# The two halves of each image added by DMA within SBUF

## The chip, the cores and the metric

The program runs on the 8 NeuronCores of one Trainium2 chip. Each core has TensorE (PE, matrix multiplication into PSUM), VectorE (DVE), ScalarE (ACT), GpSimd (POOL), SyncE (SP, which here only issues DMAs) and 16 DMA engines; the engines run beside each other and meet at semaphores. The metric is the device time in microseconds of the slowest core. All cores run the same program on their own data, without messages between them.

## The reference

The input x holds 32 images of 128 channels by 48 x 48 pixels (N = 2304). Two residual blocks follow each other:

```python
x = x + _L0_conv_ref(_gn(x), ...)
x = x + _L1_conv_ref(_gn(x), ...)

def _gn(v, G=32, eps=1e-05):
    g = v.reshape(B_, G, C_ // G, H_, W_)
    m = jnp.mean(g, axis=(2, 3, 4), keepdims=True)
    s = jnp.var(g, axis=(2, 3, 4), keepdims=True)
    return ((g - m) / jnp.sqrt(s + eps)).reshape(v.shape)
```

The first block is a convolution whose 3 x 3 kernel is made for each image from its channel means and from maxima over 16 x 16 patches, with a 1 x 1 convolution (128 to 32 channels) ahead of it and one (32 to 128) behind it. The second is a landmark attention with 8 heads of 16 and 64 landmarks, an iterated pseudo-inverse and a residual convolution of 33 taps. The pseudo-inverse starts from a scale that is a maximum over all 32 images; so each core does the first block and the landmark part of all 32 images, and the attention itself for the last four in its order, which are its own.

What the change touches is the mean of each image: `_gn(x)` needs, for each channel, the sum and the sum of squares over the 2304 pixels; the sums of the four channels of a group are then joined by a small matmul.

## The kernel before

The program has three phases one after the other: the convolution phase (all 32 images, up to about 345 us), the pseudo-inverse, and the attention of the core's four images. The change lies in the convolution phase.

There the instructions of every engine are written out in rounds t = -3 to 34. In a round, several images are at different stages: image t+3 is loaded and its half sum, squares and patch maxima are taken, image t+2 gets its statistics and its kernel, image t+1 is convolved, image t gets its residual, and images t-1 to t-3 their landmark sums, scores and softmax. Every engine runs its own list in order and waits on semaphores; nothing reorders the work at run time.

The names: X is a ring of five images in SBUF (XRING), loaded by SP (`load`, line 226; from image 5 on it waits for the residual of the image that lay in that place). `hx` is one buffer of 128 x 1152 for the half sum: first half of an image plus its second half. POOL writes it (`image_half`, line 254). ScalarE then sums it along the free dimension with a Copy that has an accumulator (`image_mean`, line 532), which gives the mean in `st`; its semaphore `x_mean` also says that hx may be written again. ScalarE takes the squares from X directly (`image_square`, line 527).

From the mean the round goes on: PE `group_stats` (line 741), VectorE `statistics` (lines 357 to 374; line 364 gives the variance v2), POOL `rstd` (line 272, the power -1/2), VectorE `scale` (line 390 gives wcs, the scaled 1 x 1 weights, and line 395 xl, the landmarks), then PE with the kernel and the convolution of the next round. POOL's list in a round t is: spread the keys of image t-3 (line 281, waits for ScalarE's copy of queries and keys, line 571), long sum of image t-1 (line 261, waits for its residual), power (272), waits for wcs and xl, second sum (267), half sum of image t+3 (254), softmax factors (287). VectorE's residual (line 351, four a round) releases the load of a later image into the ring.

Of the kernel before, what the change touches and what calls it, by code (L numbers as in the profile page):

```python
# [7 lines left out]
ALU = mybir.AluOpType  # L8
# [5 lines left out]
B, C, HH, WW = 32, 128, 48, 48  # L14
N = HH * WW
# [24 lines left out]
XRING = 5  # L40
# [37 lines left out]
def build(nc, x, tables, weights, skew, consts, out):  # L78

    with ExitStack() as whole:  # L80
# [37 lines left out]
        pm3, m3 = sb(whole, "pm3", [128, PAIRS, NCH]), sb(whole, "m3", [128, PAIRS])  # L118

        phase_conv(nc, locals())  # L120


# [9 lines left out]
def phase_conv(nc, g):  # L132
# [8 lines left out]
    with ExitStack() as ph:  # L141
        t_ = lambda name, shape, dt=F32: sb(ph, "c_" + name, shape, dt)
        s = lambda name: sem(ph, name)
# [8 lines left out]
        X, junk = g["X"], g["junk"]  # L152
# [13 lines left out]
        hx = t_("hx", [C, N // 2])  # L166
# [4 lines left out]

        x_loaded = [s(f"x_loaded{r}") for r in range(XRING)]
        k_loaded, t_loaded, w_loaded, zeroed, bias_ps, bias_ready = (s(n) for n in ("k_loaded", "t_loaded", "w_loaded", "zeroed", "bias_ps", "bias_ready"))
        x_half, x_mean, x1_half, x1_sums, x1_mean, x1_squared = (s(n) for n in ("x_half", "x_mean", "x1_half", "x1_sums", "x1_mean", "x1_squared"))
        st_ps, st_var, st_rstd = (s("st_" + n) for n in ("ps", "var", "rstd"))
        n_xs, n_sel, n_t, n_wps, n_w = (s("n_" + n) for n in ("xs", "sel", "t", "wps", "w"))
        f_ready, f_evac, conv_ready, y_ready, out_ready, resid = (
# [36 lines left out]
        def rounds(one):  # L214

            for t in range(-3, B + 3):
                one(t)
# [3 lines left out]
        @block.sync  # L221
        def _(sp):
            def load(b):
                if b >= XRING:
                    sp.wait_ge(resid, OGR * (b - XRING + 1))
                sp.dma_start(X[:, b % XRING, :], x[b]).then_inc(x_loaded[b % XRING], 16)

            load(0)
            sp.dma_start(K[:], g["consts"]).then_inc(k_loaded, 16)
            sp.dma_start(T[:], g["tables"]).then_inc(t_loaded, 16)  # L230
            load(1)
            sp.dma_start(g["W"][:], g["weights"]).then_inc(w_loaded, 16)
            for b in range(2, B):
                load(b)
                if b == B // 2:
                    skew = g["skew"].tensor
                    for dst, rows, shift in ((TM[:], 128, 0), (TNP[0:32], 32, TZ - 128), (TNP[32:128], 96, 128 + 32 * (TZ - 1))):
                        sp.dma_start(dst, bass.AP(skew, shift, [[TZ - 1, rows], [TZ * 128, NH], [1, 128]])).then_inc(d_taps, 16)

        @block.gpsimd  # L240
        def _(pool):
            p = nc.gpsimd

            def wait(semaphore, value):

                pool.wait_ge(semaphore, value)
                pool.sem_inc(pool_gate, 1)

            def image_half(u):

                wait(x_loaded[u % XRING], 16 * (u // XRING + 1))
                if u >= 1:
                    wait(x_mean, u)
                p.tensor_tensor(hx[:], X[:, u % XRING, 0:N // 2], X[:, u % XRING, N // 2:N], ALU.add).then_inc(x_half, 1)  # L254

            def x1_half_1(b):

                wait(resid, OGR * (b + 1))
                p.drain()
                seg = X1[:, b % MINE, :].rearrange("p (m s) -> p m s", s=SEG)  # L260
                p.tensor_tensor(sum1[:], seg[:, :, 0:SEG // 2], seg[:, :, SEG // 2:SEG], ALU.add)  # L261

            def x1_half_2(b):
                if b >= 1:
                    wait(x1_sums, b)
                p.drain()
                p.tensor_tensor(sum2[:], sum1[:, :, 0:SEG // 4], sum1[:, :, SEG // 4:SEG // 2], ALU.add).then_inc(x1_half, 1)  # L267

            def rstd(t):

                wait(st_var, turn(t))
                p.tensor_tensor(r2[:], v2[:], mhalf[:], ALU.pow).then_inc(st_rstd, 1)

            def spread_keys(l):

                wait(l_qk, l + 1)
                if l >= FIRST:
                    p.tensor_scalar(QL[:, l - FIRST, :], qk[:, 0, :], QSCALE / SEG, 1.0, ALU.mult, ALU.mult)
                    p.tensor_scalar(KL[:, l - FIRST, :], qk[:, 1, :], 1.0 / SEG, 1.0, ALU.mult, ALU.mult)
                    p.drain()  # L280
                p.tensor_tensor(kbd[:], qk[:, 1:2, :].to_broadcast([128, NH, LM]),
                                pmask[:].unsqueeze(2).to_broadcast([128, NH, LM]), ALU.mult).then_inc(l_kbd, 1)

            def normalise(y):

                wait(l_rc, y + 1)
                p.tensor_tensor(XALL[:, y % (2 * MINE), :].rearrange("p (a j) -> p a j", a=PAIRS), ex[:],
                                RC[:, y, :].unsqueeze(2).to_broadcast([128, PAIRS, LM]), ALU.mult).then_inc(l_xs, 1)

            def halo(c):  # L290

                wait(d_v, c + 1)
                copy_halo(p, VH, VP, c).then_inc(d_vh, 1)
                p.drain()

            blocks = (*g["XD"], *g["BD"], *(VH[:, NT // 3 * j:NT // 3 * (j + 1), :] for j in range(3)))
            p.memset(neg[:], -1e30)
            p.memset(mhalf[:], -0.5)
            p.memset(st[:], 0.0)
            p.memset(XS[:], 0.0)  # L300
            p.memset(FP[:], 0.0)
            wait(k_loaded, 16)
            p.tensor_scalar(pmask[:], K[:, K_HP:K_HP + NH], 1.0 / (SEG * SEG), 1.0, ALU.mult, ALU.mult)
            p.drain()
            pool.sem_inc(zeroed, 1)

            def one(t):

                if here(t - 3):
                    spread_keys(t - 3)  # L310
                if here(t - 1) and t - 1 < B - 1:
                    x1_half_1(t - 1)
                if here(t + 2) or here(t - 2):
                    rstd(t)
                if here(t + 2):
                    wait(n_xs, t + 3)
                if here(t - 2):
                    wait(l_xl, t - 1)
                if here(t - 1) and t - 1 < B - 1:
                    x1_half_2(t - 1)  # L320
                if here(t + 3):
                    image_half(t + 3)
                if t == B - 1:
                    spread_heads(p, QBDb, QL[:, 0:1, :], g["hmask"]).then_inc(d_qbd, 1)
                if t == B:
                    halo(1)
                if t == B + 1:
                    halo(4)
                if here(t - 3):
                    normalise(t - 3)  # L330
                if t == B - 1:
                    halo(0)
                if t == B:
                    halo(2)
                    halo(3)
                if t == B + 1:
                    halo(5)
                if 0 <= t < len(blocks):
                    p.memset(blocks[t][:], 0.0)

            rounds(one)
# [176 lines left out]
        def _(act):  # L518
# [9 lines left out]

            def image_mean(u):

                act.wait_ge(x_half, u + 1)
                a.activation(junkm[:, u % 2], hx[:], ACT.Copy, scale=1.0 / N, accum_out=st[:, u % 2, 0:1]).then_inc(x_mean, 1)

            def x1_square(b):
# [645 lines left out]
def spread_heads(p, dst, src, mask):  # L1180

    shape = [128, mask.shape[1], LM]
    return p.tensor_tensor(dst[:], src.to_broadcast(shape), mask.unsqueeze(2).to_broadcast(shape), ALU.mult)
# [20 lines left out]
def copy_halo(p, VH, VP, c):  # L1204

    skip, stop = (1 if c == 0 else 0), (TPC - 1 if c == NCH - 1 else TPC)
    p.drain()
    p.tensor_copy(VH[0:32, TPC * c + skip - 1:TPC * (c + 1) - 1, :], VP[0:32, TPC * c + skip:TPC * (c + 1), :])  # L1208
    p.drain()
    last = p.tensor_copy(VH[96:128, TPC * c + 1:TPC * c + stop + 1, :], VP[96:128, TPC * c:TPC * c + stop, :])  # L1210
    return last
# [710 lines left out]
```

## Time and profile before

The time is 748.12 us, the median of 3 runs (747.51 to 749.53). The profiled execution took 747.19 us, of which the span of the slowest core, from its first to its last instruction, is 745.4 us.

| engine | busy us | share of the span | instructions |
|---|---|---|---|
| PE (matmul) | 641.6 | 86% | 6806 |
| PEld (weight load, beside PE) | 365.7 | 49% | 6806 |
| DVE | 542.7 | 73% | 1145 |
| ACT | 528.3 | 71% | 1189 |
| POOL | 399.6 | 54% | 372 |

The DMA queue of SP moved 44.79 MB in the span. The spans of the eight cores lie between 738.9 and 745.4 us. The shares are means over phases with different limits; a stage has to be read by itself. Busy time of PE is the time in which a matmul is in flight, and matmuls are pipelined. In rows of the time line, the two numbers ahead of the engine are the start and the time taken in microseconds; what stands in brackets is the engine's idle time just before and what ended it.

### The profile page before, as it was taken

The page shows a single profiled execution, that of the slowest core. Times are in us where ns is not written, and L with a number is a line of the kernel's source. Part 1 is how long each engine was busy: PE and PEld are TensorE (multiplying, and loading weights), DVE is VectorE, ACT ScalarE, POOL GpSimd, SP SyncE. Part 2 cuts the span into 40 slices and gives each one's busy share as a digit, 9 for nine tenths or more (in the row PEclk, how much of TensorE's full clock was granted, in tenths as well). Part 3 has the DMA queues.
Part 4 walks back from the last instruction along what each step waited for, and adds up shares of the span by engine and source line. Part 5 has one row for each costly group of instructions (what it writes and reads, how often), then busy time and mean ns, then how long its engine had stood idle before and what let it go on. Part 6 is the DMA issues. An engine that isn't in the chain of part 4 may idle for free. (4 is left out here: it accounts for less than half of the span.)

```text
span 745.4 us, 17944 instructions; the slowest of 8 cores (738.9 to 745.4 us)
## 1 busy us (share of the span) xinstructions
PE 641.6 (86%) x6806; PEld 365.7 (49%) x6806; DVE 542.7 (73%) x1145; ACT 528.3 (71%) x1189; POOL 399.6 (54%) x372
## 2 busy tenths in 40 slices
PE   1899898899999989986679989988999899989884
PEld 0444444444444444444368875445654465446431
DVE  2798888889898889857459995675467646773376
ACT  3699999999999999966358978554755476545520
POOL 3589888898888888864315425322432243323300
PEclk9999999999999999999999999999999999999887
DMA  8342333443322333000000000000100010001001
GB/s 261 133 165 102 113 127 128 152 161 129 128 108 109 112 121 129 2 1 1 1 1 1 1 2 3 1 1 6 61 1 1 1 66 2 0 1 66 3 0 64
DMA packets 7941, 45.94 MB, mean 62 GB/s; under 512 B 688, under 2 KB 2736, under 8 KB 3376
## 3 DMA queue, kind: packets, MB, share of 16 engines
q1 hardware_dynamic: 7856, 44.79, 16.7%
q8 instruction: 55, 0.90, 0.5%
q14 instruction: 30, 0.25, 0.1%
HBM read 40.07 MB, written 4.72 MB: 60 GB/s over the span
## 5 line engine op out<-in xcount | busy, mean ns | idle before, releaser
L726 PE MATMUL PS<-c_FP,c_Wd 128*64 128x288 f32 x768 | 106.5, 411 | 0.7 <-ACT c_FP L553 0.7
L351 DVE SCALAR_TENSOR_TENSOR X<-PS,c_bias_o,X 128x576 f32<-128x576 f32 x128 | 98.3, 803 | 1.8 <-PE PS L695 1.8
L383 DVE TENSOR_REDUCE c_raw<-X 128x3 f32<-128x768 f32 x96 | 87.0, 931 | 0.0
L254 POOL TENSOR_TENSOR c_hx<-X 128x1152 f32<-128x1152 f32 x32 | 84.4, 2637 | 2.3 <-DVE c_wcs L390 2.0
L1392 DVE TENSOR_REDUCE M<-PS 128x8 bf16<-128x512 f32 x72 | 46.4, 686 | 52.7 <-PE PS L1642 52.7
L713 PE MATMUL PS<-X,c_wcs 128*32 128x384 f32 (+1 forms) x768 | 77.7, 495 | 1.1 <-ACT c_FP L553 0.5
L1497 ACT ACTIVATE E<-PS 128x768 f32<-128x768 f32 x48 | 38.4, 813 | 53.9 <-PE PS L1689 53.9
L1420 DVE RECIPROCAL rec<-PS 128x384 f32<-128x384 f32 x24 | 61.4, 2558 | 18.8 <-PE PS L1720 18.8
L261 POOL TENSOR_TENSOR c_sum<-X 128x1152 f32<-128x1152 f32 x31 | 71.0, 2291 | 4.9 <-issue 4.6
L527 ACT ACTIVATE junk<-X 128x2304 bf16<-128x2304 f32 x32 | 68.9, 2153 | 1.9 <-DMA X<-in_x 1.6
L726 PEld LDWEIGHTS PS<-c_FP,c_Wd 128*64 128x64 f32 x768 | 51.4, 135 | 34.1 <-ACT c_FP L553 2.8
L538 ACT ACTIVATE junk<-X 128x2304 bf16<-128x2304 f32 x32 | 67.7, 2115 | 0.0
L553 ACT ACTIVATE c_FP<-PS,c_fb 128x384 f32<-128x384 f32 x96 | 53.8, 609 | 16.8 <-PE PS L713 16.7
L1371 POOL TENSOR_TENSOR E<-E 128x512 f32<-128x512 f32 x32 | 40.6, 1268 | 30.7 <-ACT E L1489 30.7
L695 PE MATMUL PS<-c_Y,c_T 32*128 32x288 f32 x512 | 55.5, 446 | 1.3 <-DVE X L351 1.3
L267 POOL TENSOR_TENSOR c_sum<-c_sum 128x576 f32<-128x576 f32 x31 | 40.6, 1311 | 26.2 <-DVE c_xl L395 25.7
L1208 POOL COPY VH<-X 32x384 f32<-32x384 f32 (+1 forms) x24 | 11.4, 476 | 79.6 <-ACT X L1519 77.1
L1489 ACT ACTIVATE E<-PS 128x1024 f32<-128x1024 f32 x36 | 36.9, 1026 | 16.2 <-PE PS L1613 16.2
L579 ACT ACTIVATE c_ex<-PS,c_nmx 128x64 f32<-128x64 f32 x128 | 38.3, 315 | 13.5 <-DVE c_nmx L421 13.5
L1748 PE MATMUL PS<-X,W 128*128 128x384 f32 x72 | 32.9, 538 | 11.4 <-ACT X L1519 11.4
L989 POOL TENSOR_SCALAR V<-Q 128x512 f32<-128x512 f32 x24 | 20.1, 837 | 40.9 <-DVE Q L1050 22.7
L1402 DVE TENSOR_REDUCE pm<-PS 128x1 f32<-128x384 f32 x36 | 19.9, 554 | 26.7 <-PE PS L1760 26.7
(204 smaller groups left out, 1558.8 us busy)
## 6 DMA issues: line engine op xcount, KB each, us to landing
X<-in_x SPq DMA_DIRECT2D x32, 1152.0 KB, 6.3
out<-X SPq DMA_DIRECT2D x3, 1152.0 KB, 4.2
out<-X SPq DMA_DIRECT2D x1, 768.0 KB, 3.3
c_T<-in_tables SPq DMA_DIRECT2D x1, 609.5 KB, 10.7
TM<-in_skew SPq DMA_DIRECT2D x1, 512.0 KB, 8.8
TNP<-in_skew SPq DMA_DIRECT2D x1, 384.0 KB, 11.4
out<-X SPq DMA_DIRECT2D x1, 384.0 KB, 2.3
K<-in_consts SPq DMA_DIRECT2D x1, 377.0 KB, 8.6
```

The costliest lines, as they stand in the source:

```text
L254: p.tensor_tensor(hx[:], X[:, u % XRING, 0:N // 2], X[:, u % XRING, N // 2:N], ALU.add).then_inc(x_half, 1)
L261: p.tensor_tensor(sum1[:], seg[:, :, 0:SEG // 2], seg[:, :, SEG // 2:SEG], ALU.add)
L351: v.scalar_tensor_tensor(out_rows(X1[:, b % MINE, :], half, par), PS[:, O_BANK + par:O_BANK + par + 3:2, 0:YCOLS].rearrange("p h (i w) -> ...
L383: v.tensor_reduce(raw2[:, n % 2, KK * k:KK * (k + 1)], part, axis=AX.XY, op=ALU.max)
L527: a.activation(junk[:, int(u == 1)], src, ACT.Square, scale=N ** -0.5, accum_out=st[:, u % 2, 2:3])
L538: a.activation(junk[:, 1], src, ACT.Square, scale=N ** -0.5, accum_out=st[:, b % 2, 3:4]).then_inc(x1_squared, 1)
L553: a.activation(FP[:, per * c:per * (c + 1), 1:WW + 1], PS[:, f_bank(c), F_COLS[c]].rearrange("p (i w) -> p i w", w=WW), ACT.Relu, bias=fb[ ...
L695: last = mm(PS[:, O_BANK + q, 0:YCOLS], wfz[rows, q, :], Y[rows, b % 2, YCOLS * half:YCOLS * (half + 1)], start=True, stop=True)
L713: last = mm(dst[:, WW * (first - per * c):WW * (last_ - per * c)], wcs[:, m % 2, :], rows[:, r0:r0 + 2 * (last_ - first) - 1:2, :], start= ...
L726: last = mm(PS[64 * h:64 * (h + 1), Y_BANK + half, Y_COLS], Wd[:, m % 2, 64 * dx:64 * (dx + 1)], FP[:, i0:i0 + 2 * per - 1:2, dx:dx + WW], ...
L1392: v.tensor_reduce(bass.AP(groups.tensor, groups.offset, [list(groups.ap[0]), [ROWS, PAIRS], [1, 2]]), PS[:, AUX[bank], :].rearrange("p (g ...
L1420: v.reciprocal(rec[:], PS[:, DEN_BANK, 0:CW])
```

## The change

POOL's addition of the two halves becomes two DMAs. SP copies the first half of the image from X into hx (`copy_half`, a new function); it waits until the image is loaded and, from the second image on, until ScalarE has taken the mean of the image before. POOL waits for that copy and issues a second DMA, which adds the second half from X onto hx. Its arrival is what ScalarE's mean waits for (a DMA counts 16 on its semaphore). The two waits that POOL had ahead of its addition are now on SP. On SP the copies stand between the loads: the first ahead of the loads of images 2 to 4, and then the copy of image b-2 ahead of the load of image b.

```diff
+            def copy_half(u):
+
+                sp.wait_ge(x_loaded[u % XRING], 16 * (u // XRING + 1))
+                if u >= 1:
+                    sp.wait_ge(x_mean, u)
+                sp.dma_start(hx[:], X[:, u % XRING, 0:N // 2]).then_inc(hx_copied, 16)
+
             load(0)
             sp.dma_start(K[:], g["consts"]).then_inc(k_loaded, 16)
             sp.dma_start(T[:], g["tables"]).then_inc(t_loaded, 16)
             load(1)
             sp.dma_start(g["W"][:], g["weights"]).then_inc(w_loaded, 16)
-            for b in range(2, B):
-                load(b)
+            for b in range(2, B + 2):
+                if b == 2:
+                    copy_half(0)
+                    load(2)
+                    load(3)
+                    load(4)
+                    copy_half(1)
+                    copy_half(2)
+                if b >= XRING:
+                    if b - 2 < B:
+                        copy_half(b - 2)
+                    if b < B:
+                        load(b)
...
             def image_half(u):
 
-                wait(x_loaded[u % XRING], 16 * (u // XRING + 1))
-                if u >= 1:
-                    wait(x_mean, u)
-                p.tensor_tensor(hx[:], X[:, u % XRING, 0:N // 2], X[:, u % XRING, N // 2:N], ALU.add).then_inc(x_half, 1)
+                wait(hx_copied, 16 * (u + 1))
+                p.dma_start(hx[:], X[:, u % XRING, N // 2:N], accum_op=ALU.add).then_inc(x_half, 16)
...
             def image_mean(u):
 
-                act.wait_ge(x_half, u + 1)
+                act.wait_ge(x_half, 16 * (u + 1))
```

POOL's list before, one round of the convolution phase (line, operation, tile written and read, what is waited for):

```order
L281 TENSOR_TENSOR c_kbd<-c_qk,c_pmask 128x512 [waits l_qk]
L261 TENSOR_TENSOR c_sum1<-X1 128x1152 [waits resid]
L272 TENSOR_TENSOR c_r2<-c_v2,c_mhalf 128x2 [waits st_var]
L267 TENSOR_TENSOR c_sum2<-c_sum1 128x576 [waits n_xs,l_xl,x1_sums]
L254 TENSOR_TENSOR c_hx<-X 128x1152 [waits x_loaded1,x_mean]
L287 TENSOR_TENSOR XALL<-c_ex,RC 128x256 [waits l_rc]
```

POOL's list of the same round in the changed kernel, whose lines stand 16 lower down:

```order
L297 TENSOR_TENSOR c_kbd<-c_qk,c_pmask 128x512 [waits l_qk]
L277 TENSOR_TENSOR c_sum1<-X1 128x1152 [waits resid]
L288 TENSOR_TENSOR c_r2<-c_v2,c_mhalf 128x2 [waits st_var]
L283 TENSOR_TENSOR c_sum2<-c_sum1 128x576 [waits n_xs,l_xl,x1_sums]
L270 DMA c_hx<-X 128x1152 [waits hx_copied]
L303 TENSOR_TENSOR XALL<-c_ex,RC 128x256 [waits l_rc]
```

The half sum keeps its place, and everything around it too; a DMA stands there now, with the wait for the copy in place of those for the image and for the mean.

SP's list from its start in the changed kernel (in the kernel before, the loads follow each other with nothing between them but the constants at the start and the taps in the middle):

```order
L226 DMA X<-in_x 128x2304
L236 DMA K<-in_consts 128x754
L237 DMA c_T<-in_tables 128x1219
L226 DMA X<-in_x 128x2304
L239 DMA W<-in_weights 128x513
L233 DMA c_hx<-X 128x1152 [waits x_loaded0]
L226 DMA X<-in_x 128x2304 x3
L233 DMA c_hx<-X 128x1152 [waits x_mean,x_loaded1]
L233 DMA c_hx<-X 128x1152 [waits x_mean,x_loaded2]
L233 DMA c_hx<-X 128x1152 [waits x_mean,x_loaded3]
L226 DMA X<-in_x 128x2304 [waits resid]
L233 DMA c_hx<-X 128x1152 [waits x_mean,x_loaded4]
```

The first copy stands ahead of the loads of images 2 to 4, and from image 5 on copies and loads take turns.

## Rows read from the trace of the kernel before

**Rows 1.** Convolution stage: stretch, us; busy PE, PEld, DVE, ACT, POOL; clock, DMA share, GB/s.

```profile
66.00:312.00 246.00, 225.62 (x2506) 114.26 (x2506) 216.94 (x581) 232.91 (x577) 215.34 (x158) 1.00 0.32 117
```

**Rows 2.** POOL's time line, one round and the next half sum.

```profile
160.06 2.64 POOL L254 TENSOR_TENSOR c_hx<-X 128x1152 f32<-128x1152 f32 x1
...
163.59 1.04 POOL L281 TENSOR_TENSOR c_kbd<-c_qk,c_pmask 128x512 f32<-128x512 f32 x1 [0.32 <-ACT c_qk L571]
164.79 2.29 POOL L261 TENSOR_TENSOR c_sum<-X 128x1152 f32<-128x1152 f32 x1 [0.16 <-issue]
167.04 0.70 POOL L272 TENSOR_TENSOR c_r<-c_v,c_mhalf 128x2 f32<-128x2 f32 x1
168.58 1.32 POOL L267 TENSOR_TENSOR c_sum<-c_sum 128x576 f32<-128x576 f32 x1 [0.84 <-DVE c_xl L395]
169.84 2.65 POOL L254 TENSOR_TENSOR c_hx<-X 128x1152 f32<-128x1152 f32 x1
```

**Rows 3.** ACT's time line, the same round: the mean and the third evacuation.

```profile
163.25 1.22 ACT L532 ACTIVATE c_junkm<-c_hx 128x1152 bf16<-128x1152 f32 x1
...
166.25 0.58 ACT L553 ACTIVATE c_FP<-PS,c_fb 128x384 f32<-128x384 f32 x1 [0.50 <-PE PS L713]
```

**Rows 4.** DVE's time line, the same round: the variance and the last two residuals.

```profile
165.98 0.16 DVE L364 SCALAR_TENSOR_TENSOR c_v<-PS,c_g 128x2 f32<-128x2 f32 x1
...
168.49 1.53 DVE L351 SCALAR_TENSOR_TENSOR X<-PS,c_bias_o,X 128x576 f32<-128x576 f32 x2
```

**Rows 5.** Time lines of ACT and POOL, an early round.

```profile
45.60 1.18 ACT L532 ACTIVATE c_junkm<-c_hx 128x1152 bf16<-128x1152 f32 x1
...
48.62 0.70 POOL L272 TENSOR_TENSOR c_r<-c_v,c_mhalf 128x2 f32<-128x2 f32 x1 [0.52 <-DVE c_v L364]
...
51.45 2.64 POOL L254 TENSOR_TENSOR c_hx<-X 128x1152 f32<-128x1152 f32 x1
```

**Rows 6.** SP's time line: DMA issues, the slowest and a usual one.

```profile
2.10 1.04 SPq L226 DMA_DIRECT2D X<-in_x  x1
...
160.26 0.35 SPq L226 DMA_DIRECT2D X<-in_x  x1
```

**Rows 7.** Stretches of 1 us around the load issued at 160.26.

```profile
161.00:162.00 1.00, 0.79 (x7) 0.59 (x5) 0.84 (x5) 1.00 (x1) 1.00 (x1) 1.00 0.00 0
162.00:163.00 1.00, 1.00 (x14) 0.61 (x18) 1.00 (x2) 1.00 (x4) 1.00 (x2) 1.00 0.57 120
...
165.00:166.00 1.00, 0.92 (x16) 0.34 (x16) 0.58 (x6) 0.75 (x2) 1.00 (x1) 1.00 0.96 406
166.00:167.00 1.00, 1.00 (x14) 0.51 (x12) 1.00 (x4) 0.75 (x2) 1.00 (x1) 1.00 0.01 0
```

**Rows 8.** DMA issues of the page: count, KB each, median us to landing.

```profile
X<-in_x SPq DMA_DIRECT2D x32, 1152.0 KB, 6.3
out<-X SPq DMA_DIRECT2D x3, 1152.0 KB, 4.2
out<-X SPq DMA_DIRECT2D x1, 768.0 KB, 3.3
...
out<-X SPq DMA_DIRECT2D x1, 384.0 KB, 2.3
```

**Rows 9.** Start: ACT's and POOL's time line, W's landing, a stretch; then later half sums.

```profile
8.69 1.28 ACT L527 ACT_TABLE_LOAD   x1 [8.69 <-DMA X<-in_x]
...
W<-in_weights SPq DMA_DIRECT2D x1, 256.5 KB, 14.0
...
18.00:25.50 7.50, 5.59 (x54) 2.90 (x53) 4.43 (x15) 3.41 (x8) 3.32 (x2) 1.00 0.93 326
...
10.51 2.61 POOL L254 TENSOR_TENSOR c_hx<-X 128x1152 f32<-128x1152 f32 x1 [0.28 <-issue]
...
42.53 2.65 POOL L254 TENSOR_TENSOR c_hx<-X 128x1152 f32<-128x1152 f32 x1
...
306.94 2.63 POOL L254 TENSOR_TENSOR c_hx<-X 128x1152 f32<-128x1152 f32 x1
```

More of the change, by code:

```diff
@@ L173, in phase_conv @@
         k_loaded, t_loaded, w_loaded, zeroed, bias_ps, bias_ready = (s(n) for n in ("k_loaded", "t_loaded", "w_loaded", "zeroed", "bias_ps", "bias_ready"))
-        x_half, x_mean, x1_half, x1_sums, x1_mean, x1_squared = (s(n) for n in ("x_half", "x_mean", "x1_half", "x1_sums", "x1_mean", "x1_squared"))
+        hx_copied, x_half, x_mean, x1_half, x1_sums, x1_mean, x1_squared = (s(n) for n in ("hx_copied", "x_half", "x_mean", "x1_half", "x1_sums", "x1_mean", "x1_squared"))
         st_ps, st_var, st_rstd = (s("st_" + n) for n in ("ps", "var", "rstd"))
```

## The prediction

> **What bounds the kernel now.** I read the stage table first. In the convolution stage every engine is loaded: of 246 us ScalarE is busy 232.91, PE 225.62, VectorE 216.94, POOL 215.34, and the 16 DMA engines 0.32 of the time [rows 1]. So the question is not which engine is fullest but which wait closes the round. POOL's own order shows the round: from one addition of halves to the next is 169.84 - 160.06 = 9.78 us [rows 2]. ScalarE closes it. It starts the mean of an image at 163.25, 0.55 us after POOL has finished that image's addition (160.06 + 2.64 = 162.70), so it does not wait for POOL; its only idle time in the round is the 0.50 us before its third evacuation, for a PE matmul that stands behind the group statistics, which themselves need the mean [rows 2, 3]. POOL is nearly as full, but it waits for ScalarE's copy of the queries and keys before it starts the keys' spreading at 163.59 [rows 2].
>
> The change takes work off POOL and puts a longer path between two ScalarE means. So I need the loop through the half sum: the mean of image u, group statistics, variance on VectorE, the power on POOL (it starts at 167.04 although the variance was out by 166.14, because the long sum ran until then), the scale factors on VectorE, the second sum, and then the addition of the next image [rows 2, 4]. When nothing is in the way this takes 51.45 - 45.60 = 5.85 us from the start of a mean to the start of the next image's addition; the power starts 3.02 us after the mean and the addition 2.83 us after the power [rows 5]. Call L the time from there until the half sum is usable. The round is then the larger of 9.78 and 5.85 + L. At present L is 2.64, so the loop has slack, and it becomes the bound once L is over 3.93.
>
> **What goes.** 32 additions of 2.64 us on POOL [rows 2]. Worth nothing: POOL's next large step waits for ScalarE's copy by 0.32 us already [rows 2], so the freed time becomes idle time in front of it. VectorE's wait for the power (variance out at 166.14, power at 167.04) stays too, since the sum ahead of it does not start sooner.
>
> **The copy on SP.** 32 copies of 576 KB inside SBUF, each after the mean of the image before has freed the buffer. No row shows a copy from SBUF to SBUF; the stores to memory are nearest: 384 KB land after 2.3 us, 768 KB after 3.3, 1152 KB after 4.2 [rows 8]. This is a line of 1.35 us fixed and 2.47 us per 1000 KB, so 2.8 us for 576 KB; the loads of X (6.3 us for 1152 KB, so 3.1 for 576 by size alone) give the upper end. The mean takes 1.2 us [rows 3, 5], so the copy is there at about 4.0 us after the mean's start, and POOL asks for it at 5.85: hidden, with 1.8 us to spare. It is queued on SP between loads. The load in front of it waits for a round's last residual, which ends at 168.49 + 1.53 = 170.02 [rows 4], and the next mean, at 163.25 + 9.78, comes later still, so the copy is not held up by that wait; in the other direction a load waits for a copy only where it would wait for its residual anyway.
>
> **The add on POOL.** 32 DMAs that read X's second half and hx and write hx. Here L is new, and no row shows such a transfer. Bounds: for the issue on POOL, SP's fastest is 0.33 us and its slowest 1.04 [rows 6], POOL's old addition 2.64 [rows 2]; I take 1.0, the slow issue. For the data, one pass of 576 KB would land after 2.8 us by the stores' line, two passes (two operands are read for each result) are the 1152 KB of the store, 4.2 us [rows 8], three passes one after another 1.35 + 4.28 = 5.6. I take two: L = 1.0 + 4.2 = 5.2 us alone.
>
> It is not alone. The load of X that waits for the residual is issued when that ends, at 170.0 (the one before it at 160.26, a round earlier [rows 6]), so 3.0 us after the power; the add starts 2.83 us after the power. They start together, 0.17 us apart. The load's data flow from about 162.5 to 166.0, 2.3 us after its issue, and hold the DMA engines 0.57 of the first and 0.96 of the last microsecond, with nothing before 162 [rows 7]. The add's data start 1.0 + 0.75 us after its issue; it has 0.75 us of the engines for itself and 2.1 us of its 2.85 left when the load arrives. Shared half and half these 2.1 take 4.2, and L is 1.75 + 0.75 + 4.2 + 0.6 = 7.3 us. No row shows large transfers of two queues at once, so L lies between 5.2 and 7.3; I take the middle, 6.3, since the load needs 3.5 us for what the store moves in 2.85 and so leaves gaps.
>
> What the row shows is engines that are 0.96 busy under one load. The Trainium skill ("DMA: Bandwidth & Descriptors", section "Issuing engines are not separate DMA queues") says that DMAs from any issuing engine run on the same 16 engines and interleave; by it the half share would hold and the sum below would come to 861 us, and without it to 805 us. The skill's "Collectives: The Full Stack", section "The bandwidth ceiling: the fold count and why AG ≠ RS ≠ AR", says that an adding transfer is slower because it reads two sources, and gives a measured ratio of 1.93; no run here shows it yet.
>
> **The sum.** Round: 5.85 + 6.3 = 12.15 us against 9.78, so 2.37 longer. From the fifth half sum (42.53) to the last (306.94) are 27 rounds [rows 9]: 27 x 2.37 = 64.0 us.
>
> The start costs extra. The first copy waits for X's first image, there at 8.69, and then stands on SP's queue behind the tables, the second image and W, which is issued after the 1.04 us issue that starts at 2.10 [rows 6] and lands 14.0 us later, so at about 17.2 [rows 9]. The copy's data follow (1.4 us): landed at about 18.6. The add behind it meets the loads of images 2 to 4, moved behind that copy, on engines that are 0.93 busy then [rows 9]: 18.6 + 1.75 + 5.7 + 0.6 = 26.6 us, where the addition ended at 10.51 + 2.61 = 13.1 [rows 9]. That is 13.5 us. The next four half sums each take 5.2 in place of 2.64 us with no load beside them, 4 x 2.56 = 10.2. Together 23.7 us, which nothing gives back, since every later round hangs on the one before.
>
> At the end 0.55 us of the old slack is used up. Sum: 64.0 + 23.7 - 0.55 = 87 us. The profiled execution took 747.19 us for a span of 745.4; the prediction is 747 + 87 = 834 us. The median of the runs is 0.9 us above that execution, which is nothing beside the range. The later stages stay as they are.
>
> **Rivals.**
> - *The add has the engines to itself* (the load yields): L = 5.2, round 11.05, 27 x 1.27 = 34.3, and 23.7 - 0.55: 805 us. For it: the load's data start 0.75 us later than the add's. Against it: 0.96 busy engines.
> - *The add moves like one store*: L = 1.0 + 2.8 = 3.8, under 3.93, so the rounds stay at 9.78 and only the start is lost, 13.5 + 4 x 1.16 - 0.55: 765 us. Against it: two operands are read.
> - *The add is slow in itself*: 2.64 us on POOL to issue and three passes, L = 2.64 + 5.6 = 8.3 with no sharing: round 14.15, 27 x 4.37 = 118, start 13.5 + 4 x 5.66: 901 us, and more with the load beside it. For it: no row speaks of such an add at all.
> - *Not slower.* The first copy runs beside the loads in flight and not behind them, landing at 8.7 + 2.8 = 11.5, and the add takes no longer than POOL's old one; the loop keeps its slack and the time is 746 to 749 us. It decides at L = 3.93, and at a start no later than 13.1 for the first mean. Against it: W, 256.5 KB, landed 14.0 us after its issue because it stood behind what was issued before it, and 3.93 is only 1.1 us more than one plain store of that size. A gain proper would need ScalarE's round to shorten, and no work is taken from ScalarE or PE.
>
> **How the numbers follow.** Shared engines, 815 to 861 us: 0.48, likeliest, 834. Alone: 0.20. Slow in itself: 0.21. Like one store: 0.07. Not slower: 0.04. The range 785 to 925 leaves out the last two and a third of the slow case. About 0.3% (2.2 us) is what a measurement of this kernel can tell from no change: faster by more 0.01, within 0.03, slower by more 0.96, from the same cases.
>
> **What would show it.** In the changed profile ScalarE's mean waits for hx by about 2.4 us a round where it now starts 0.55 us behind it; the distance of two means is 12.1 us; POOL's DMA takes about 1 us of POOL and lands some 6 us after it starts; PE's busy share of the stage falls to about three quarters. The first mean starts near 26 us. If POOL waits at the add for the copy, the step on the copy is wrong. If the round stays at 9.8 us, the one on L is wrong. If the granted clock of TensorE, 1.00 in this stage [rows 1], were lower in the gaps, the matmuls would add to it, which I do not count.

## The result and the profile after

The changed kernel takes 895.67 us (median of four runs, 893.48 to 900.62) against 748.39 us (747.51 to 749.53) before: 1.198 times the time, with a 95% interval of 1.192 to 1.203, or 147 us more where 87 were forecast. The time is inside the forecast range of 785 to 925. In some executions the cores of one die show a lower granted clock and are some per cent longer; these are left out of the times here and below. The page of the profiled execution (895.28 us), cut to the span, the engines, the two queues that carry the transfers, two groups (busy us, mean ns, idle us before it and what ended it) and three DMA issues (count, KB each, median us to landing):

```profile
span 893.5 us, 17976 instructions; the slowest of 8 cores (879.2 to 893.5 us)
PE 681.0 (76%) x6806; PEld 378.3 (42%) x6806; DVE 544.8 (61%) x1145; ACT 533.8 (60%) x1189; POOL 346.2 (39%) x372
...
q1 hardware_dynamic: 12464, 63.67, 20.8%
q0 software_dynamic: 4608, 18.88, 11.3%
...
L548 ACT ACTIVATE c_junkm<-c_hx 128x1152 bf16<-128x1152 f32 x32 | 37.3, 1166 | 121.8 <-DMA c_hx<-X 121.6
L277 POOL TENSOR_TENSOR c_sum<-X 128x1152 f32<-128x1152 f32 x31 | 70.6, 2279 | 88.2 <-issue 83.7
...
X<-in_x SPq DMA_DIRECT2D x32, 1152.0 KB, 7.2
c_hx<-X SPq DMA_DIRECT2D x32, 576.0 KB, 3.0
c_hx<-X POOLq DMA_DIRECT2D x32, 576.0 KB, 7.3
```

ScalarE's mean, which started 0.55 us behind the addition before [rows 2, 3], now waits for the adding DMA (queue q0) for 121.6 us. The add lands 7.3 us after its issue, and a load of X (queue q1, which carries SP's copies too) needs 7.2 us where it needed 6.3 [rows 8].

The convolution stage, in the columns of [rows 1], has become 153 us longer as it is cut here, and every engine idles in it: PE is busy 0.73 of it, POOL 0.49, and the granted clock is 0.85 in place of 1.00.

```profile
66.00:465.00 399.00, 290.94 (x2842) 141.31 (x2844) 247.43 (x658) 269.08 (x641) 196.93 (x178) 0.85 0.58 164
```

ScalarE's time line (start us, duration us; in brackets the idle time before it and what ended it): the first mean, the fifth, two in the middle and the last.

```profile
30.69 1.16 ACT L548 ACTIVATE c_junkm<-c_hx 128x1152 bf16<-128x1152 f32 x1 [18.10 <-DMA c_hx<-X]
...
76.15 1.16 ACT L548 ACTIVATE c_junkm<-c_hx 128x1152 bf16<-128x1152 f32 x1 [1.26 <-DMA c_hx<-X]
...
292.35 1.16 ACT L548 ACTIVATE c_junkm<-c_hx 128x1152 bf16<-128x1152 f32 x1 [6.68 <-DMA c_hx<-X]
...
303.74 1.18 ACT L548 ACTIVATE c_junkm<-c_hx 128x1152 bf16<-128x1152 f32 x1
...
458.46 1.16 ACT L548 ACTIVATE c_junkm<-c_hx 128x1152 bf16<-128x1152 f32 x1 [1.96 <-DMA c_hx<-X]
```

The fifth mean started at 45.60 before [rows 5]. So the start costs 30.5 us. From there to the last mean are 27 rounds of (458.46 - 76.15) / 27 = 14.16 us, against 9.79 [rows 9]: 4.36 us each and 118 us in all. The rest of the kernel is unchanged (118 + 30.5 against a span longer by 148.1 us). The rounds are not alike: most of them go by turns, about 11.6 and about 16 us. Two neighbouring ones on the time lines of POOL (its add; the first row is the first add of all) and of SP (the load of X):

```profile
19.29 1.06 POOL L270 DMA_DIRECT2D c_hx<-X  x1 [8.99 <-DMA c_hx<-X]
...
282.41 0.91 POOL L270 DMA_DIRECT2D c_hx<-X  x1
...
298.19 0.90 POOL L270 DMA_DIRECT2D c_hx<-X  x1
```

```profile
282.63 0.33 SPq L226 DMA_DIRECT2D X<-in_x  x1
...
300.14 0.33 SPq L226 DMA_DIRECT2D X<-in_x  x1
```

In the first round the load is issued 0.22 us after the add, and the mean follows the add's issue by 292.35 - 282.41 = 9.94 us. In the second the load comes 1.95 us after the add, and the mean follows by 303.74 - 298.19 = 5.55 us. This distance is the prediction's L. Over the 27 rounds it is 7.81 us in the mean: over 8 us in 12 of them (9.83 in the mean), 6.19 in the other 15. (In seven of these 15 the mean waits for no DMA: the add has landed, and ScalarE's own list is late.) What the queues moved, in stretches of 1 us that begin at 284.5, 286.5, 288.5 and 289.5, and then at 299.5, 300.5 and 303.5 (packets, MB, share of 16 engines):

```profile
q1 hardware_dynamic: 37, 0.34, 107.0%
...
q1 hardware_dynamic: 28, 0.26, 106.0%
...
q0 software_dynamic: 33, 0.15, 75.4%
q1 hardware_dynamic: 16, 0.08, 21.1%
...
q0 software_dynamic: 48, 0.22, 109.8%
q1 hardware_dynamic: 5, 0.00, 0.8%
...
q0 software_dynamic: 47, 0.22, 107.5%
...
q0 software_dynamic: 46, 0.21, 106.3%
...
q1 hardware_dynamic: 48, 0.44, 105.2%
```

In these two rounds the transfers do not share the engines; they take turns. In the first the load has them alone until about 288 and the add follows; in the second the add goes first at some 0.22 MB in a microsecond, and the load, issued meanwhile, follows. The profile counts 144 packets for one load, nine for each of 16 engines.

Turns are the usual case and not the only one. Of the 27 rounds the load goes first in 12 and the add in ten, the last two have no load, and in three, where the load is issued 0.72 to 0.85 us after the add, the two move side by side (L is 8.74, 7.35 and 7.95 us). The stretch from 431 to 432, in the last of these:

```profile
q1 hardware_dynamic: 24, 0.22, 54.1%
q0 software_dynamic: 23, 0.11, 52.5%
```

The Trainium skill ("DMA: Bandwidth & Descriptors", section "Queues, rings and completion order") says that an engine changes between the rings it has work for only at packet boundaries, and typically drains some 9 to 17 descriptors of one before it moves on. If the profile's nine packets are such descriptors, an engine's part of a load goes in one turn by that rule. The two rounds agree with it, the three mixed ones (54.1% beside 52.5%) do not; why they mix is not settled.

Why by turns? PE's clock has to do with it. Stretches of 1 us, in the columns of [rows 1]:

```profile
287.00:288.00 1.00, 0.00 (x0) 0.00 (x0) 0.48 (x1) 0.00 (x0) 0.00 (x0) 1.00 0.99 221
...
289.00:290.00 1.00, 0.00 (x0) 0.00 (x0) 0.00 (x0) 0.00 (x0) 0.00 (x0) 0.50 1.11 221
...
298.00:299.00 1.00, 1.00 (x8) 0.52 (x6) 0.76 (x2) 0.93 (x5) 1.00 (x2) 0.50 0.00 0
...
300.00:301.00 1.00, 1.00 (x22) 0.70 (x22) 1.00 (x4) 0.73 (x2) 0.00 (x0) 1.00 1.10 221
```

While everything waits for the late add, PE stands idle, the granted clock falls to 0.50 (1.2 of 2.4 GHz), and it is back at 1.00 by 300. After that the matmuls that the residual needs run slowly at first, so the load, which waits for that residual, is issued 1.95 us after the next add in place of 0.22. It no longer gets ahead. That add is early, PE's wait is short, the clock stays at 1.00, and in the round after the load is in time to go first again.

### The profile page after: what moved, and what is told of

It is laid out like the page before. It is cut to its first block and busy times, and to the rows that moved or that the text cites. A ratio compares the mean times of both kernels' runs of the same rounds, so it can differ in the third digit from the quotient of the medians.

```text
span 893.5 us, 17976 instructions; the slowest of 8 cores (879.2 to 893.5 us)
## 1 busy us (share of the span) xinstructions
PE 681.0 (76%) x6806; PEld 378.3 (42%) x6806; DVE 544.8 (61%) x1145; ACT 533.8 (60%) x1189; POOL 346.2 (39%) x372
## 5 line engine op out<-in xcount | busy, mean ns | idle before, releaser
L742 PE MATMUL PS<-c_FP,c_Wd 128*64 128x288 f32 x768 | 118.4, 447 | 0.7 <-ACT c_FP L569 0.7
L757 PE MATMUL PS<-c_st,K 128*32 128x4 f32 x288 | 9.5, 189 | 133.2 <-ACT c_junkl L559 105.0
L548 ACT ACTIVATE c_junkm<-c_hx 128x1152 bf16<-128x1152 f32 x32 | 37.3, 1166 | 121.8 <-DMA c_hx<-X 121.6
L729 PE MATMUL PS<-X,c_wcs 128*32 128x384 f32 (+1 forms) x768 | 87.9, 549 | 0.9 <-ACT c_FP L569 0.6
L373 DVE COPY c_gm<-PS 128x2 f32<-128x2 f32 x36 | 5.7, 158 | 132.1 <-PE PS L757 131.9
L742 PEld LDWEIGHTS PS<-c_FP,c_Wd 128*64 128x64 f32 x768 | 57.6, 152 | 43.6 <-issue 15.2
L757 PEld LDWEIGHTS PS<-c_st,K 128*32 128x32 f32 x288 | 7.6, 121 | 156.3 <-ACT c_junkm L548 153.5
L711 PE MATMUL PS<-c_Y,c_T 32*128 32x288 f32 x512 | 66.8, 524 | 1.3 <-DVE X L367 1.3
L569 ACT ACTIVATE c_FP<-PS,c_fb 128x384 f32<-128x384 f32 x96 | 51.8, 573 | 26.6 <-PE PS L729 26.5
L303 POOL TENSOR_TENSOR XALL<-c_ex,RC 128x256 f32<-128x256 f32 x32 | 19.3, 604 | 67.7 <-DVE RC L442 67.7
```

Source lines behind the costliest of these rows:

```text
L569: a.activation(FP[:, per * c:per * (c + 1), 1:WW + 1], PS[:, f_bank(c), F_COLS[c]].rearrange("p (i w) -> p i w", w=WW), ACT.Relu, bias=fb[ ...
L711: last = mm(PS[:, O_BANK + q, 0:YCOLS], wfz[rows, q, :], Y[rows, b % 2, YCOLS * half:YCOLS * (half + 1)], start=True, stop=True)
L729: last = mm(dst[:, WW * (first - per * c):WW * (last_ - per * c)], wcs[:, m % 2, :], rows[:, r0:r0 + 2 * (last_ - first) - 1:2, :], start= ...
L742: last = mm(PS[64 * h:64 * (h + 1), Y_BANK + half, Y_COLS], Wd[:, m % 2, 64 * dx:64 * (dx + 1)], FP[:, i0:i0 + 2 * per - 1:2, dx:dx + WW], ...
```

## The experiments

Theory A: the loop from one half sum to the next is the bound, as predicted, and its new length is the add's own time plus a wait for the load of X, which goes whole when its data start first. Rivals: the add is slow in itself (the prediction's third rival, nearest in number at 901 us); the slow clock is a cost of its own; the copy on SP holds up the loop. All ratios are to the kernel before, timed beside each experiment; L and rounds are read from the time lines as above.

**No loads in the rounds (e7).** The loads from the sixth image on are left out, with the waits for them.

```
-    if b < B:
-        load(b)
```

> Edit to the changed kernel: the loads of images 5 to 31 are left out (the ring keeps its first five images, so the later results are not those of the reference); copies and adds stay. Theory A: the add is alone, L is 4.7 to 5.0 us in every round, rounds of 10.6 to 11 us, 785 to 805 us. Theory B (slow add): L stays between 5.5 and 10 us, over 870 us.

Measured 813.98 us, 1.088 [1.085, 1.091]. The add's DMA to landing, from the view of its line, and the stage:

```profile
DMA to landing us min/median/max: 4.8/4.8/10.6
```

```profile
66.00:370.00 304.00, 261.94 (x2708) 129.59 (x2708) 234.75 (x625) 253.57 (x613) 185.88 (x170) 0.93 0.41 110
```

The add alone lands 4.8 us after its start (5.2 was forecast for L alone; L is 5.09 here and never over 8), so it is not slow in itself: that rival falls. The rounds are 11.28 us, and 82 of the 147 us are gone with the loads. I missed the time by 9 us: rounds of 10.6 to 11 were forecast, but the way from a mean to the next add is 6.19 us and not 5.85. In ten of the 27 rounds the power starts 3.8 us after the mean in place of 3.0, because POOL's long sum still runs, as in the kernel before [rows 2, 3].

**Loads behind the copy (e1).** On SP each load is issued after the copy that follows the next mean, not ahead of it.

```
+    copy_half(3)
...
-    if b - 2 < B:
-        copy_half(b - 2)
+    if b - 1 < B:
+        copy_half(b - 1)
     if b < B:
         load(b)
```

> Edit: on SP each load of X (from image 5 on) stands behind the copy that came after it, so it starts about 1.5 us after a mean, some 4 us ahead of the add and not beside it. Theory A (two large transfers of different queues do not mix: the one whose data start first goes through, and the add, at 5.5 us alone, is held up to 10 us by a load that starts just ahead of it): L is 5.5 to 6.5 us in every round, the rounds are 11.4 to 12.3 us and no longer alternate between 11.6 and 16, the time is 825 to 845 us. Theory B (the add is slow and uneven by itself): L keeps its 5.5 to 10 us and the time stays at 890 to 900 us. Theory C (the halved PE clock in every second round is what costs): the time falls only as far as the clock rises, by less than 20 us.

Measured 833.49 us, 1.113 [1.105, 1.120]. L is 5.83 us in the mean and over 8 once in 27; the round is 12.01. The same transfers in another order on SP give back 62 us. That is theory A's case: what costs is when the load starts.

**Loads later by a wait (e9).** A load waits for a step of the next image's statistics as well.

```
+    sp.wait_ge(n_t, b - XRING + 3)
     sp.dma_start(X[:, b % XRING, :], x[b]).then_inc(x_loaded[b % XRING], 16)
```

> Edit to the changed kernel: each load of X from image 5 on waits, besides the residual, for VectorE's kernel factors of the same round, which come about 1.6 us later; nothing else is moved, load and add still overlap in time. Theory A (of two queues' transfers the one whose data start first goes through whole): now the add starts first in every round, L is about 5.5 us, the rounds 11.4 to 12.2 us without alternation, 820 to 845 us. Rival (the engines are shared half and half whenever both are in flight): L is 7 to 7.5 us in every round, rounds of 13 us, 855 to 875 us.

Measured 846.76 us, 1.131 [1.125, 1.138]: 2 us over the range of A, well under the rival's. POOL's add, SP's load and ScalarE's mean in one round:

```profile
247.30 0.91 POOL L271 DMA_DIRECT2D c_hx<-X  x1 [1.51 <-DMA c_hx<-X]
```

```profile
248.63 0.33 SPq L227 DMA_DIRECT2D X<-in_x  x1
```

```profile
252.96 1.16 ACT L549 ACTIVATE c_junkm<-c_hx 128x1152 bf16<-128x1152 f32 x1 [2.32 <-DMA c_hx<-X]
```

With the load 1.3 us behind the add, L is 5.66 us here, 5.74 in the mean and over 8 in two rounds, and rounds no longer go by turns. The price is the first row's bracket: the copy, queued behind the later load, is late. POOL waited 27.7 us for copies over 11 rounds, the first four images included, where it waited 21.3 over nine in the changed kernel.

**PE kept busy (e6).** Twelve matmuls, whose result nobody reads, stand ahead of PE's wait for the mean.

```
+    pe.wait_ge(resid, OGR * t + 2)
+    for _ in range(12):
+        mm(PS[:, O_BANK, 0:256], gmat, K[:, 0:256], start=True, stop=True)
     pe.wait_ge(x_mean, n + 1)
```

> Edit to the changed kernel: ahead of the group statistics PE runs 12 matmuls of 256 columns into a bank that is free there, so that it is not idle while it waits for the mean. Theory A with the clock as the cause of the alternation (after a long wait PE runs a round at half clock, the residual and with it the load come 2 us later, behind the add; after a short one at full clock, and the load gets in just ahead of it): at full clock every load gets in ahead, L is about 10 us in every round, all rounds are 15 to 16 us, the time is 930 to 960 us. Theory C (the halved clock costs the time): the clock is near 1.00, and the time falls to 850 to 875 us.

Measured 949.74 us, 1.270 [1.267, 1.273].

```profile
66.00:500.00 434.00, 393.75 (x3325) 243.25 (x3326) 233.49 (x622) 253.73 (x608) 188.78 (x170) 0.98 0.56 149
```

The clock is 0.98 in the stage, and the kernel is 54 us slower. L is over 8 us in 25 of 27 rounds (10.03 in those), the round 16.08. At this clock the load goes first in 22 rounds and mixes with the add in three (issued 0.60 to 0.68 us after it; L is 9.06 to 9.78 us). The rival that the clock costs time of its own falls: in the changed kernel the slow clock saves time, because it delays the load. The matmuls themselves are not free: they take 5.45 us, and where the mean comes sooner the group statistics wait for them, in six rounds by some 13 us together. Still the way from a mean to the next add is only 6.42 us in the mean against 6.35, while L is longer by 1.84, which makes 50 of the 54 us.

**Not an addition (e3).** The second half is copied over the first, so the first half is left out of the mean.

```
-    p.dma_start(hx[:], X[:, u % XRING, N // 2:N], accum_op=ALU.add).then_inc(x_half, 16)
+    p.dma_start(hx[:], X[:, u % XRING, N // 2:N]).then_inc(x_half, 16)
```

> Edit: POOL's DMA is a plain copy of the second half onto hx and adds nothing (the first half is left out of the mean). Theory A with two reads for each sum: alone it lands about 1.3 us sooner than the add (4.2 in place of 5.5 us), but behind a load it waits as long as before: 27 rounds shorter by 1.3 us, 855 to 870 us. If the adding itself costs nothing: 890 to 900 us. If the adding is what makes it wait for the load: L is 4.2 us everywhere and the time 790 to 810 us.

Measured 858.9 us, 1.146 [1.139, 1.154]: so 37 of the 147 us are gone without the adding; the rest comes with the path through a DMA.

```profile
DMA to landing us min/median/max: 3.0/5.5/10.1
```

Alone a plain copy lands after 3.0 us, the add after 4.8; L is still over 8 us in 7 of 27 rounds, behind loads. In most rounds with the load in front the copy does not wait for all of it: its packets start 3.4 to 4.6 us after its issue, beside the load's, where the add's started after 5.3 at the earliest beside such loads (issued some 0.2 us after it).

**POOL adds what SP copied (e2).** The copy stays, the adding DMA becomes an addition on POOL.

```
-    p.dma_start(hx[:], X[:, u % XRING, N // 2:N], accum_op=ALU.add).then_inc(x_half, 16)
+    p.tensor_tensor(hx[:], hx[:], X[:, u % XRING, N // 2:N], ALU.add).then_inc(x_half, 1)
```

> Edit: the copy stays on SP, but POOL adds the second half onto hx itself; only the adding DMA is undone. Theory A: the copy lands within 5.85 us of the mean, so the rounds go back to 9.8 us; what remains is the late first copy (19 us in place of an addition from 10.5 on) and some of the next ones: 755 to 765 us. Rival (the copies themselves come late behind the loads on SP's queue): POOL waits for them in most rounds, rounds of 10.5 to 12 us, 775 to 810 us.

Measured 771.31 us, 1.030 [1.024, 1.034]. The rounds are 9.8 us again, so the copy is hidden in them and holds up nothing: the last rival falls, but for two places. At the start the fifth mean is 13 us late. And two rounds in the middle take 14.8 and 12.1 us, 7.3 us in all: the tables of taps (tiles TM and TNP) are loaded after the 17th image on SP, ahead of a copy. POOL waits for copies six times (us, times, longest):

```profile
POOL c_hx L270 <- DMA c_hx<-X: 23.5, 6, 8.4
```

My expectation lacked the taps and missed by 6 us.

**Two half sums, an image ahead (e4).** The buffer is doubled, and the copy and the add run one image earlier, so that the loop has a whole round for them; POOL adds the first four images itself.

```
+    hx = t_("hx", [C, 2, N // 2])
...
+    sp.wait_ge(x_mean, u - 1)
...
+    if t <= 0:
+        first_half(t + 3)
+    if t >= 0 and here(t + 4):
+        image_half(t + 4)
```

> Edit: two buffers hx, the copy and the adding DMA of an image one round earlier than in the changed kernel (each has a whole further round to land), and the first four images added by POOL as in the kernel before, with the first loads in their old order. Theory A (the cost is the latency L in the loop from mean to mean, and the start): rounds of 9.8 us, 745 to 752 us, the same as before; ScalarE waits for no half sum. Rival (the transfers cost by what they take: DMA engines, SBUF, POOL's issue): rounds of 10.2 us or more, 760 us or more.

Measured 903.89 us, 1.21 [1.202, 1.218]: a plain miss, 150 us over. POOL's time line in one round:

```profile
238.41 0.90 POOL L261 DMA_DIRECT2D c_hx<-X  x1
...
242.62 1.04 POOL L295 TENSOR_TENSOR c_kbd<-c_qk,c_pmask 128x512 f32<-128x512 f32 x1 [1.48 <-ACT c_qk L587]
248.44 2.26 POOL L275 TENSOR_TENSOR c_sum<-X 128x1152 f32<-128x1152 f32 x1 [4.77 <-issue]
250.65 0.71 POOL L286 TENSOR_TENSOR c_r<-c_v,c_mhalf 128x2 f32<-128x2 f32 x1
```

The long sum sits 4.77 us behind the keys with nothing that the profile shows to wait for ("issue"). In the code a drain stands ahead of it, which waits for POOL's earlier work; the add of 238.41 was still moving data between 246 and 247 and no longer from 248. The page puts 151.6 us of such waits on this sum over its 31 images. The power and with it the whole loop stand behind it.

**The same without drains (e5).** The drains ahead of the two sums are replaced by semaphores for just the sums that they protect, and the add's semaphore becomes one for each buffer.

```
-    p.drain()
+    if b >= 1:
+        wait(x1_half, b)
...
-    p.drain()
+    wait(x1_first, b + 1)
```

> Edit: as the run with two buffers hx, and the two drains around POOL's long sums are replaced by waits on semaphores that POOL's own sums raise. Theory A' (theory A, and a drain on POOL waits until POOL's own DMA has landed, which put the whole of L back into POOL's list in the run before): rounds of 9.8 us, 745 to 755 us. Rival (the transfers themselves slow the other engines, and the drain is where it shows): rounds stay above 12 us, over 800 us.

Measured 765.6 us, 1.024 [1.021, 1.028]: 138 us less than with the drains, so the drains were e4's cost. In the changed kernel the same drains stand, but off the path: when a drain has held the long sum until the add is in, the power behind it still waits for the variance, by 0.62 us in the round of 292.35, as the mean itself has waited for the add. With the 11 us over my range go waits of SP (for X's loads ahead of copies) and of POOL (for late copies); us, times, longest:

```profile
POOL c_hx L262 <- DMA c_hx<-X: 45.4, 17, 7.8
SPq L233 <- DMA X<-in_x: 80.1, 27, 5.7
```

**A shorter mean (e8).** As e5, and POOL, which has time now, adds the half sum's halves once more, so that ScalarE's mean reads 576 elements; the long sum goes ahead of the keys.

```
+    p.tensor_tensor(qx[:], hx[:, u % 2, 0:N // 4], hx[:, u % 2, N // 4:N // 2], ALU.add).then_inc(x_quart, 1)
...
+    a.activation(junkm[:, u % 2] if u < 4 else junkm[:, u % 2, 0:N // 4], hx[:, u % 2] if u < 4 else qx[:], ACT.Copy, scale=1.0 / N, accum_out=st[:, u % 2, 0:1]).then_inc(x_mean, 1)
```

> Edit to the two-buffer kernel without drains: in the time that POOL has free it adds the half sum's two halves once more (576 columns), so ScalarE's mean reads 576 in place of 1152 columns, and POOL's long sum stands ahead of the keys. ScalarE's round is 9.3 us busy and its mean falls from 1.22 to about 0.75 us. If ScalarE still closes the round: rounds of 9.3 us, 730 to 740 us, faster than the kernel before. If VectorE or PE closes it next: 9.6 to 9.8 us, 742 to 750 us.

Measured 763.56 us, 1.019 [1.015, 1.024]: a miss. Undisturbed rounds take 9.3 us, less than the 9.79 before, but the mean round is 10.2. SP waits for loads of X that are not in yet:

```profile
SPq L235 <- DMA X<-in_x: 113.9, 26, 6.2
```

A copy that is due a round earlier needs its image a round earlier, and with five image buffers the load cannot start sooner.

**Six image buffers (e10).** As e8, with XRING 6 in place of 5, and the taps loaded after the last image.

> Edit to the quarter-sum kernel: a sixth place in the ring of images, so that a copy need not wait for its image's load, and the three loads of the taps moved behind the last image's load. Theory: the rounds of that kernel were 9.3 us wherever its copy and add were in time, and longer where the copy waited for a load; with that wait gone nearly all rounds are 9.3 us: 730 to 742 us, faster than the kernel before. Rival (the DMA engines, 0.82 busy in that kernel, are the bound): rounds of 9.7 us and more, 748 to 765 us.

Measured 736.78 us (735.23 to 739.54), 0.984 [0.980, 0.988]: 1.6% under the kernel before.

```profile
66.00:300.00 234.00, 225.24 (x2508) 114.36 (x2508) 216.66 (x584) 221.01 (x576) 207.01 (x184) 1.00 0.84 248
```

```profile
246.81 0.75 ACT L560 ACTIVATE c_junkm<-c_qx 128x576 bf16<-128x576 f32 x1
```

PE is busy 0.96 of the stage (0.92 in [rows 1]), and a mean takes ScalarE 0.75 us where it took 1.22 [rows 3]. The rounds are 9.42 us. Two more kernels tell which part of e10 does it.

**e10 without the further halving (e12).** Two half sums, no drains, six buffers, late taps, mean over 1152 elements, POOL's order as before.

> Edit to the ring-of-six kernel: no quarter sum (ScalarE's mean reads 1152 columns) and POOL's order as in the kernel before; copies and adds by DMA a round ahead as there. Theory (hiding the latency brings the kernel back to where it was, and the gain is ScalarE's shorter mean alone): rounds of 9.8 us, 745 to 752 us. Rival (taking POOL's addition away is a gain in itself once the latency is hidden): under 742 us.

Measured 748.56 us, 1.002 [0.998, 1.006]: the time of the kernel before. The copy and the add are now hidden, and POOL has 69 us of 234 to spare:

```profile
66.00:300.00 234.00, 216.62 (x2397) 109.38 (x2397) 209.02 (x558) 221.97 (x553) 165.37 (x152) 1.00 0.80 245
```

POOL's freed time by itself is worth nothing.

**e10 with all additions on POOL (e11).** POOL adds the halves and the quarters; no copying and adding DMAs.

```
-    if b >= 5:
-        copy_half(b - 1)
...
+    if here(t + 3):
+        first_half(t + 3)
```

> Edit to the ring-of-six kernel: POOL adds the halves itself again (no copy, no adding DMA); the ring of six, the late taps, POOL's order and the quarter sum stay. Theory (the DMAs pay by the time they leave POOL for the quarter sum): POOL then has 2.3 + 1.0 + 0.7 + 1.3 + 2.6 + 1.4 + 0.6 us of work and about 1 us of waits a round, 11 us, and the time is 770 to 785 us. Rival (the gain is the ring, the taps or the order): 735 to 742 us.

Measured 784.24 us, 1.050 [1.047, 1.054].

```profile
66.00:300.00 234.00, 196.63 (x2097) 98.85 (x2093) 183.60 (x488) 190.87 (x483) 209.76 (x156) 0.96 0.30 107
```

POOL is busy 0.90 of the stage and closes the round at 11.07 us. So e10's 12 us over e12 come with ScalarE's shorter mean, and the DMAs are what pays POOL's part of it. Whether e10's order of sum and keys, in which it differs from e12 too, has a share in them was not tried apart.

## Why the prediction was right, and where it was wrong

- *The number.* 895.67 lies 61 us over the value of 834 and outside the forecast's own case of shared engines (815 to 861). It is inside 785 to 925 only because the range left room for an add that is slow in itself, which it is not (e7). That the range held is luck.
- *The bound.* Right: no engine's fullness but the loop through the half sum closes the new round. Undoing the adding DMA alone (e2) or giving it a round more, with six image buffers and no drains (e12), brings the 9.8 us back.
- *What goes.* Right: POOL's freed 2.64 us are worth nothing (e12).
- *The copy on SP.* Right in most rounds: it lands after 3.0 us, where 2.8 was taken, and is hidden. But in five of the 27 rounds POOL waits for it at the add, 7.1 us together (the rest of the line below belongs to the first images):

```profile
POOL c_hx L270 <- DMA c_hx<-X: 21.3, 9, 9.0
```

  The sentence "a load waits for a copy only where it would wait for its residual anyway" looks at loads of X alone. The taps stand on SP ahead of a copy as well, and the longest of these waits (3.22 us) follows them; in e2 two rounds pay 7.3 us for the taps.
- *The add alone.* Right: an issue of 0.90 us on POOL (1.0 taken) and 4.8 us to landing (5.2 taken), between the bounds of one pass and three. A plain copy takes 3.0 us, and while its data flow the add moves some 0.22 MB in a microsecond. The Trainium skill ("Collectives: The Full Stack", section "The bandwidth ceiling: the fold count and why AG ≠ RS ≠ AR") has two source reads as the reason for a slower adding transfer. The trace agrees in size: alone, the packets of an add run for 3.0 us (e7) and those of a plain copy for 1.55 (the last two rounds of e3), some 1.9 times as long.
- *The add beside the load.* This is the step that failed: "Shared half and half these 2.1 take 4.2, and L is [...] 7.3 us", with 7.3 as the upper end and 6.3 as the value taken. In 22 of the 25 rounds with a load next to nothing is shared. The load's data also start sooner than I reckoned: I gave the add a lead of 0.75 us, with the load's data 2.3 us after its issue. In the round above they start 0.97 us after it, at 283.60, and the add's, which alone start 1.48 us after its issue, could have started at 283.89. One transfer goes whole and the other waits, so L is 9.8 or 6.2 us and 7.81 in the mean, and 12 of 27 rounds lie well over my upper end. At 1.51 us over the value taken this is 27 x 1.51 = 41 of the 61 us missed in all. The Trainium skill ("DMA: Bandwidth & Descriptors", section "Issuing engines are not separate DMA queues") says that DMAs of any issuing engine interleave, and that this meant halves was my reading. The three mixed rounds show halves, with an L of 7.35 to 8.74 us; the other 22 do not.
- *The offset of 5.85 us* from a mean to the next add is 6.35 in the mean, 27 x 0.5 = 13.5 us more. Of these 7.1 are the waits for the copy, and some 5.5 come from seven rounds in which the power starts 3.6 to 3.8 us after the mean and not 3.02, behind POOL's long sum. The same 3.79 (167.04 - 163.25) stands in [rows 2, 3]; I took the round in which nothing was in the way.
- *The start.* 23.7 us forecast, 30.5 measured. The first copy is there at 19.2 (18.6 forecast), but the add's first packets come at 24, behind loads of the next images, and from there to 30 it moves beside them, so the first mean starts at 30.69 and not near 26. Here the halves were right and the lead was wrong. The fourth half sum has a load ahead of it, which I had reckoned without: its L is 9.99 us.
- *The clock.* The last sentence before the forecast line said of a lower clock that "the matmuls would add to it". The way from a mean to the next add does not show it: after the mean of 292.35, at a clock of 0.50, it is 5.84 us. For the whole the sign is wrong: kept near full clock (0.98) the kernel takes 949.7 us (e6).
- *The rivals.* "Slow in itself" came nearest in number (901) and is refuted as a cause: the add alone takes what was forecast (e7). "Alone on the engines" (805) is close to e7's 814, where it is so.

## What to carry to other kernels

When a vector operation becomes a DMA, find the loop it stands in: the time from its operand to its use grows by issue, fixed cost and data, and freed engine time buys nothing unless that engine closed the round. Give the transfer a whole round (a second buffer, and the inputs a round earlier, too), see that no drain on the issuing engine turns it back into a wait, and use the freed engine for work taken off the one that does close the round. Of two large transfers issued within a microsecond, reckon that the one on the path may wait for the whole of the other or move beside it at half its pace, and order the issues so that it goes first, by more than a microsecond.

## What the runs showed of the hardware

- A load of 1152 KB and an add of 576 KB on two queues mostly took turns: 9.94 us from the add's issue to the mean with the load first (issued 0.22 us after the add), 5.55 with the add first (1.95 us). With 0.72 to 0.85 us between the issues they moved side by side, 7.35 to 8.74 us.
- An SBUF to SBUF add of 576 KB landed in 4.8 us alone, a plain copy in 3.0, with packets for 3.0 and 1.55 us; POOL's issue took 0.90 us for the add and 0.62 for the plain one.
- A drain on POOL held its next operation while POOL's own DMA was in flight: 903.89 us with drains, 765.6 with semaphores.
- A granted clock of 0.50 after idle stretches moved the next load's issue from 0.22 to 1.95 us behind the add's, and so made about every other round shorter.
- Not settled: in the fastest version POOL's long sum takes 2.50 us, where it took 2.29 [rows 2]:

```profile
245.90 2.50 POOL L285 TENSOR_TENSOR c_sum<-X 128x1152 f32<-128x1152 f32 x1
```
